# Layer 1's attention as an unrolled pipeline of products on halves of the array, with products without use in three pauses

## The edit

Layer 1's attention is written out image by image in periods, as layer 0's is. The contraction of 192 is cut into three slices of 64 rows; one half of the array's rows takes the query weights and the other the key weights, each with the slices in another order (values: the first and the last six heads). Scores of two heads run on the two row halves, weighted values of two heads on two column halves. Biases are added by VectorE when it empties the banks, and VectorE takes over the copy of the weighted values from ScalarE. Three units of four heads share one pair of score banks. Four jobs of the shared expert stand in the last period, where two stood behind it. `idle_products` writes to a bank that nobody reads: 24 products ahead of layer 0's attention, and 32 ahead of each layer's experts.

```diff
+PERIODS1 = range(-1, B + 1)
+EARLY1 = (0, 1, 2, 3)
...
+        wqk3 = sb("wqk3", [128, 3, 768])
+        wv3 = sb("wv3", [128, 3, 384])
...
+            def idle_products(n):
+                for _ in range(n):
+                    mm(ps[0:P, 7, 0:G * P], ident_b[:, :], mask_b[:, 0:G, :])
...
+            def attention1():
...
+                def project_qk(b, j):
+                    pe.wait_ge(m.xT, b + 1)
+                    if JOBS1[f"qk{j}", b] > 1:
+                        pe.wait_ge(m.proj_used, JOBS1[f"qk{j}", b] - 1)
+                    for n in range(3):
+                        col = (3 * j + n) * 128
+                        for k in range(3):
+                            for w in range(2):
+                                r = slice(DH * w, DH * w + DH)
+                                x_ = mm(ps[:, PROJECT + w, n * N:(n + 1) * N], wqk3[r, k, col:col + 128], xT3[b % 2][r, k, :], k == 0, k == 2)
+                    x_.then_inc(m.proj_full, 1)
+                def project_v(b, s):
+                    pe.wait_ge(m.proj_used, JOBS1[f"v{s}", b] - 1)
+                    for k in range(3):
+                        for w in range(2):
+                            r = slice(DH * w, DH * w + DH)
+                            x_ = mm(ps[0:P, PROJECT + w, 0:384], xT3[b % 2][r, k, s * P:(s + 1) * P], wv3[r, k, :], k == 0, k == 2)
+                    x_.then_inc(m.proj_full, 1)
+                def scores(b, u):
+                    pe.wait_ge(m.proj_used, JOBS1["qk1" if u else "qk0", b])
+                    if UNITS * b + u:
+                        pe.wait_ge(m.e_made, UNITS * b + u)
...
+                    for c_ in range(2):
+                        q_, k_ = ((x[(2 * b + (2 * u + c_) // 3) % 3])[:, (2 * u + c_) % 3, :] for x in (qs, ks))
+                        for s in range(2):
+                            for w in range(2):
+                                r = slice(DH * w, DH * w + DH)
+                                x_ = mm(ps[0:P, SCORES + w, c_ * HW:(c_ + 1) * HW][:, E_of(s)], q_[r, s * P:(s + 1) * P], k_[r, 0:(s + 1) * P],
+                                        False, True)
+                    x_.then_inc(m.s_full, 1)
...
+                def values(b, j):
+                    x = HEAD_PAIRS * b + j
+                    pe.wait_ge(m.eT_copied, x + 1)
...
+                    at = (j % 3) * N
+                    for kc, lo in ((0, 0), (1, P)):
+                        for w in range(2):
+                            h = 2 * j + w
+                            x_ = mm(ps[DH * w:DH * w + DH, OUT, at + lo:at + N], V[b % 2][:, kc, h * DH:(h + 1) * DH],
+                                    ET[j % 2][:, w, (0, N)[kc]:(N, HW)[kc]], kc == 0 and j % 3 == 0, kc == 1)
+                    x_.then_inc(m.pv, 1)
...
+                    for p in PERIODS1:
...
+                        if here:
+                            scores(p, 0)
+                        if last_:
+                            turn_pair(p - 1, 4)
+                            turn_pair(p - 1, 5)
+                        if p == B:
...
+                            shared_up(1, 0)
+                            shared_up(1, 1)
+                        if here:
+                            project_v(p, 1)
+                        if last_:
+                            values(p - 1, 4)
+                            values(p - 1, 5)
+                        if next_:
+                            project_qk(p + 1, 0)
+                        if here:
+                            scores(p, 1)
+                            turn_pair(p, 0)
+                            turn_pair(p, 1)
+                        if p == B:
+                            shared_up(1, 2)
+                        if last_:
+                            out_project(p - 1)
+                        if here:
+                            values(p, 0)
+                            values(p, 1)
+                            scores(p, 2)
+                            turn_pair(p, 2)
+                            turn_pair(p, 3)
+                        if next_:
+                            project_qk(p + 1, 1)
...
                 pe.wait_ge(m.gu_used, BEFORE * c.sch)
                 pe.wait_ge(m.d_used, 4 * BEFORE)
+                pe.wait_ge(m.rows, 2)
+                idle_products(32)
                 turn(0, 0, 0, True)
...
             pe.wait_ge(tk_done, 4)
+            pe.wait_ge(const_made, MADE)
+            idle_products(24)
...
+                def take_qk(b, j):
+                    dve.wait_ge(m.proj_full, JOBS1[f"qk{j}", b])
+                    for w, dst in ((0, qs), (1, ks)):
+                        x_ = nc.vector.tensor_tensor(dst[(2 * b + j) % 3], ps[:, PROJECT + w, 0:3 * N].rearrange("p (k n) -> p k n", k=3),
+                                                     bias[:, 6 * w + 3 * j:6 * w + 3 * j + 3].unsqueeze(2).to_broadcast([128, 3, N]), ALU.add)
+                    x_.then_inc(m.proj_used, 1)
...
```

More of the change, by code:

```diff
@@ L110 @@
 QUAD, PS_O, PS_X, PS_Q, PS_K = 0, 4, 5, 6, 7
+SCORES, PROJECT, TURNED, OUT, ONE = 0, 2, 4, 6, 7
+DH = 64
+UNITS, HEAD_PAIRS = 3, 6
+HW = P + N
 MADE = 17
@@ L124 @@
 EARLY = {B: (0, 1), B + 1: (2, 3)}
+PERIODS1 = range(-1, B + 1)
+EARLY1 = (0, 1, 2, 3)
+JOBS1 = count([e for p in PERIODS1 for e in (("v1", p), ("qk0", p + 1), ("qk1", p + 1), ("v0", p + 1)) if valid(e[1])])
+RESID1 = count([("bias", 0)] + [e for p in PERIODS1 for e in (("add", p - 1), ("bias", p + 2)) if valid(e[1])])
 QUADS = count([e for p in PERIODS for e in (("S", p + 1, 0), ("T", p, 0), ("S", p + 1, 1), ("T", p, 1)) if valid(e[1])])
@@ L171, in build @@
         rstd = sb("rstd", [P, 2])
-        xn = sb("xn", [P, 2, D])
-        xT = sb("xT", [KC + 1, 2, N])
+        xn3 = sb("xn3", [P, 2, 256])
+        xn = xn3[:, :, 0:D]
+        xT3 = [sb(f"xT3_{u}", [128, 3, N]) for u in range(2)]
+        xT = xT3[0][0:KC + 1, 0:2, :]
         stats2 = sb("stats2", [P, 2, 6])
@@ L182, in build @@
         V = [sb(f"V{u}", [P, 2, 768]) for u in range(2)]
[L183 to L186, removed]
+        top = sb("top", [P, 8])
+        nb = sb("nb", [P, 8])
+        sums = sb("sums", [P, 2, 8])
+        rsum = sb("rsum", [P, 2, 8])
         Ex = [sb(f"Ex{i}", [P, 2, G, N]) for i in range(2)]
-        ET = [sb(f"ET{i}", [P, 2, N]) for i in range(2)]
+        ET = [sb(f"ET{i}", [P, 2, HW]) for i in range(2)]
+        Es = [x[:, :, :, :].rearrange("p s h k -> p (s h k)").rearrange("p (a c n) -> p a c n", a=2, c=2) for x in Ex]
         OT = sb("OT", [128, 6, N])
@@ L194, in build @@
         tops = ET[0][:, :, 0:128]
+        E_of = lambda s: (slice(0, P), slice(P, HW))[s]
         O_raw, O_norm = OT[:, 0:3, :], OT[:, 3:6, :]
@@ L563, in scores @@
[L563 to L629, removed]
-                    if g_scores is not None and c.causal:
-                        scores(b_scores, g_scores, 0, first_scores)
-                    if g_scores in (0, 2) and not c.causal:
-                        scores_of_two(b_scores, g_scores, 0, first_scores)
-                    values(b, x, first, u)
-                    turn_head(b, x + 2, first)
-                    values(b, x + 1, first, u)
-                    if g == PAIRS - 1:
-                        values(b, x + 2, first, u)
-                    if g_scores is not None and c.causal:
-                        scores(b_scores, g_scores, 1, first_scores)
-                    if g_scores in (0, 2) and not c.causal:
-                        scores_of_two(b_scores, g_scores, 1, first_scores)
-                    if g < PAIRS - 1:
-                        values(b, x + 2, first, u)
@@ new lines, in turn_pair @@
+                def turn_pair(b, j):
+                    x = HEAD_PAIRS * b + j
+                    pe.wait_ge(m.e_norm, UNITS * b + j // 2 + 1)
+                    if x >= 2:
+                        pe.wait_ge(m.eT_copied, x - 1)
+                    e_ = Es[(UNITS * b + j // 2) % 2][:, :, j % 2, :]
+                    for w in range(2):
+                        at = w * HW
+                        for to, s, k in ((0, 0, 0), (P, 1, 0), (2 * P, 1, 1)):
+                            x_ = nc.tensor.transpose(ps[0:P, TURNED + j % 2, at + to:at + to + P], e_[:, w, E_of(s)][:, k * P:(k + 1) * P], ident[0:P, 0:P])
+                    x_.then_inc(m.eT_full, 1)
@@ new lines, in values @@
+                def values(b, j):
+                    x = HEAD_PAIRS * b + j
+                    pe.wait_ge(m.eT_copied, x + 1)
+                    pe.wait_ge(m.proj_used, JOBS1["v1", b])
+                    if j % 3 == 0 and x:
+                        pe.wait_ge(m.o_copied, x // 3)
+                    at = (j % 3) * N
+                    for kc, lo in ((0, 0), (1, P)):
+                        for w in range(2):
+                            h = 2 * j + w
+                            x_ = mm(ps[DH * w:DH * w + DH, OUT, at + lo:at + N], V[b % 2][:, kc, h * DH:(h + 1) * DH],
```

(227 more changed lines are left out.)

346 lines of the change are left out of this document (62 added, 284 removed).

## The program it belongs to

```python
h = h + L0_attn(layernorm(h)); h = h + L0_ffn(layernorm(h))
h = h + L1_attn(layernorm(h)); h = h + L1_ffn(layernorm(h))

def L1_attn(x):                                   # x: (8, 164, 192)
    q = einsum('bsd,hde->bshe', x, W_Q) + b_Q     # h = 12, e = 64
    k = einsum('bsd,hde->bshe', x, W_K) + b_K
    v = einsum('bsd,hde->bshe', x, W_V) + b_V
    s = einsum('bqhe,bkhe->bhqk', q, k) / 8
    s = where(tril, s, -inf)
    z = einsum('bkhe,bhqk->bqhe', v, softmax(s))
    return einsum('bqhe,hed->bqd', z, W_O) + b_O

def ffn(x):    # top-2 of 16 (layer 0) or 8 (layer 1) experts, and a shared expert
    ...
```

## Where the time went without the edit

| what | value |
|---|---|
| median of 3 runs | 891.79 us (888.49 to 900.41) |
| profiled execution, its own time | 889.8 us |
| profiled execution, its span | 887.8 us |
| TensorE busy | 818.6 us (92%) |
| VectorE busy | 422.7 us (48%) |
| ScalarE busy | 279.2 us (31%) |
| GpSimd busy | 207.0 us (23%) |
| chain that ended last | PE 79%, DVE 8%, issue 4%, DMA 4%, ACT 2%, POOL 1% |

### One profiled run, no edit

The page is one execution under the profiler, slowest core; times in us unless marked ns, Lnnn a source line. Parts: engine busy times, 40 slices in busy tenths (PEclk is TensorE's granted clock), DMA queues, the critical chain, the costliest instruction groups (busy, mean ns, idle before and its releaser), DMA issues.

```text
span 887.8 us, 18803 instructions
## 1 busy us (share of the span) xinstructions
PE 818.6 (92%) x6618; PEld 729.9 (82%) x6618; DVE 422.7 (48%) x1084; ACT 279.2 (31%) x861; POOL 207.0 (23%) x369
## 2 busy tenths in 40 slices
PE   3789898789989999999989999999999899789998
PEld 2767776579889999999967978977877779788897
DVE  6567786448411111114565656655655516412144
ACT  2133433333222222221133443533533533123310
POOL 0111322310034444420000201202103100268610
PEclk9999999789989999999999999999999979899999
DMA  6300000016159999953030000000000000167651
GB/s 189 107 1 2 13 9 7 12 29 165 32 162 269 274 265 278 269 148 67 1 80 1 7 1 7 6 0 6 6 0 6 8 6 27 43 193 211 201 121 38
DMA packets 37691, 72.43 MB, mean 82 GB/s; under 512 B 5876, under 2 KB 25345, under 8 KB 37348
## 3 DMA queue, kind: packets, MB, share of 16 engines
q1 hardware_dynamic: 25924, 46.91, 19.8%
q10 hardware_dynamic: 6720, 14.55, 5.7%
q0 software_dynamic: 4992, 10.23, 4.1%
HBM read 63.54 MB, written 8.13 MB: 81 GB/s over the span
## 4 chain that ended last, share of the span: by engine, by line
PE 79%; DVE 8%; issue 4%; DMA 4%; ACT 2%; POOL 1%; ACTq 0%; POOLq 0%; DVEq 0%
PE ps L493 74%; DMA xs<-normal_rows,from_row 3%; DVE hg L1609 3%; PE ps L622 3%; DVE ET L1581 2%; PE ps L986 1%; DVE xn L1604 1%; ACT OT L1108 1%; DMA w<-in_xp 0%; POOL xs L2018 0%; ACT w L1058 0%; ACT Ex L1200 0%; POOL carrier L2011 0%; PE ps L658 0%; PE ps L531 0%
## 5 line engine op out<-in xcount | busy, mean ns | idle before, releaser
L493 PE MATMUL ps<-xsT,w 96*128 96x128 f32 (+1 forms) x1280 | 155.1, 279 | 0.0
L493 PEld LDWEIGHTS ps<-xsT,w 96*128 96x128 f32 (+1 forms) x1280 | 150.0, 188 | 0.3
L1887 DVE TENSOR_TENSOR hg<-sg,ps 128x512 f32<-128x512 f32 (+1 forms) x52 | 29.3, 563 | 170.3 <-PE ps L493 147.8
L493 PE MATMUL ps<-xT,wqk 96*128 96x164 f32 (+1 forms) x576 | 87.4, 308 | 1.3 <-ACT xT L1187 1.3
L493 PEld LDWEIGHTS ps<-xT,wqk 96*128 96x128 f32 (+1 forms) x576 | 83.2, 192 | 5.9 <-issue 5.0
L493 PE MATMUL ps<-wd,gT 128*82 128x192 f32 x448 | 81.0, 326 | 0.3 <-ACT LG L1191 0.3
L2018 POOL DMA_INDIRECT xs<-normal_rows,from_row x52 | 50.9, 978 | 91.7 <-DVE from_row L1903 82.1
L1079 ACT ACTIVATE Ex<-ps,nb 82x82 f32<-82x82 f32 (+1 forms) x192 | 66.4, 361 | 16.8 <-DVE nb L1455 16.2
L493 PEld LDWEIGHTS ps<-wd,gT 128*82 128x82 f32 x448 | 67.5, 151 | 4.3 <-ACT LG L1191 0.4
L493 PE MATMUL ps<-kT,qT 32*82 32x164 f32 (+2 forms) x672 | 64.1, 286 | 1.9 <-ACT Ex L1200 1.2
L493 PE MATMUL ps<-ET,V 82*64 82x82 f32 (+1 forms) x384 | 62.2, 290 | 3.4 <-ACT OT L1108 3.3
(11 more groups left out here) (219 smaller groups left out, 1404.2 us busy)
## 6 DMA issues: line engine op xcount, KB each, us to landing
w<-in_we_gate SPq DMA_DIRECT2D x28, 384.0 KB, 4.5
w<-in_we_up SPq DMA_DIRECT2D x28, 384.0 KB, 4.8
w<-in_we_down ACTq DMA_DIRECT2D x28, 384.0 KB, 4.0
w<-in_we_gate SPq DMA_DIRECT2D x24, 144.0 KB, 2.4
w<-in_we_up SPq DMA_DIRECT2D x24, 144.0 KB
w<-in_we_down ACTq DMA_DIRECT2D x24, 144.0 KB
normal_rows<-xn SPq DMA_DIRECT2D x16, 120.0 KB
XN<-expert_out SPq DMA_DIRECT2D x4, 480.0 KB
```

The costliest lines, as they stand in the source:

```text
L493: return nc.tensor.matmul(o, l, r, start=start, stop=stop, skip_group_check=True)
L1887: nc.vector.tensor_tensor(hg[u][0:c.mc, 0:c.nch, :], sg[u][0:c.mc, 0:w].rearrange("p (c n) -> p c n", c=c.nch), ps[0:c.mc, 3 + u, 0:w].rea ...
```

## Expected

The prediction took TensorE, by the columns it streams, to bound layer 1's attention (busy 33.68 of 33.84 us an image). Its terms summed as 892 - 50 + 8 - 6 - 3 = 841 us, between 820 and 862.

## Measured

The changed kernel takes 836.83 us (median of 4 runs, 834.96 to 838.98), the kernel before 891.11 us beside it (4 runs, 888.49 to 900.41). The profiled execution has a span of 833.0 us, 54.8 us less than before.

The account below looks back on a forecast made before the run.

Parts of the forecast that it names:

- The mechanism: Layer 1's attention: TensorE's streamed columns count; two products on different halves side by side cut them from 15,216 to 10,512 an image.
- perfect pairs 65 us, of which 50 would come: Layer 1's attention: ideal overlap saves 8.1 us an image, 65 for eight; with imperfect overlap 50 was taken.
- New waits, 1 us an image: Layer 1's attention: the score banks are one pair, so new waits cost 1 us an image, 8 us.
- The layer's end, 6 us back: End of layer 1's attention, at clock 0.50 for 8.83 us: filling it with the shared expert's products returns 6 us.
- The products without use, about 3 us: Pauses such as the gathers of 2.95 and 2.62 us: these products hold the clock, about 3 us won.
- The rival, 940 us: Layer 1's attention: pairs run one after the other, 3,504 more columns, 6.1 us an image, 940 us; slower had chance 0.04.

## Review

### Why the prediction was right

The prediction said 841 us, 820 to 862; 836.83 was measured. The mechanism was right; two of its four terms had the wrong size, in directions that cancelled, so that coming within 5 us was in part luck. Predicted were 50 us won by the pairs, 8 lost in waits, 6 won at the layer's end and 3 by the products without use. In the two traces TensorE's busy time in the eight images fell by 65, its waits there grew by 10, the layer's end lost 3.3, and the stretches ahead of and behind layer 1's attention, where the products without use stand, gave 3.2: together 54.9.

**The main cause.** Layer 1's attention was bound by TensorE, and two products on different halves of the array stream at the same time. An image fell from 33.84 to 26.98 us, 54.9 us over eight images of the 54.8 that the span lost. With both products of a pair put on the same half, in the same order and on the same banks, the projections and scores took 11.4 us an image more, at clock 1.00 as in the changed kernel. With the halves kept but issued one after the other, the period was 33.43 us, almost what it had been. For the weighted values no run put both on one half; their rate shows the overlap, as four heads of 246 columns took 1.00 us, where 984 columns one after the other would be 1.70 at 1.73 ns. So the unrolled order, the larger units and the saved instructions are worth little by themselves here; the new cut of the contraction even costs more columns, and pays only because they overlap.

**The step that was mis-sized: perfect pairs 65 us, of which 50 would come.** The prediction counted columns at 1.73 ns, which with perfect pairs saves 8.1 us an image, 65 in all, and took off 15, since layer 0's products on quarters run at 1.27 times the ideal. TensorE's busy time fell by 33.68 - 25.56 = 8.12 us an image, 65 us in all. The loss that was taken off was about right for the pairs (15.8 us for 8,208 paired columns, 1.11 times their 14.2 us). What failed was to count the kernel before at the ideal rate: it took 24.6 us for the same work, whose 12,912 columns are 22.3 us at that rate, 1.10 times it. Above all the weighted values lost there, 0.57 us a head for 246 columns that are 0.43 us. A loss that is charged to the new form has to be looked for in the old one too.

**New waits, 1 us an image: right in size, wrong in place.** TensorE's idle time went from 0.16 to 1.42 us an image. The prediction expected it at the one pair of score banks, and TensorE never waited there in a steady image. It waits 0.91 us for VectorE to empty the projections' banks and 0.35 us for ScalarE's copy of the logits. When VectorE took the projections earlier, the wait fell to 0.35 us, 0.8 us for its copy of the weighted values came up, and the period grew by 0.3 us: it is the order of VectorE's work that TensorE meets, and one step moved doesn't free it.

**The layer's end, 6 us back: it didn't come.** The prediction had the stretch at clock 0.50 filled with products of the shared expert. Four of its jobs stand in the last period, but TensorE waits ahead of them (1.31 us for a norm, 0.86 us for a copy):

```profile
652.68 0.49 PE L640 MATMUL ps<-consts,xn 82*96 82x82 f32 x4 [1.31 <-DVE xn L1435]
...
654.61 1.09 PE L507 MATMUL ps<-ET,V 82*64 82x164 f32 x8 [0.86 <-DVE OT L1413]
```

The clock is at 0.58 and then 0.50 from 653 to 663 us, and the first of the jobs run at half speed. What lies in the attention beside the images' periods is 1.1 us longer than before, and the shared expert's block behind them, two jobs shorter, gave 2.2 us less than these jobs took.

**The products without use, about 3 us: a few us, not settled.** In the pause ahead of layer 0's experts they do what was expected: the clock stays at 1.00, and the first tile takes 3.74 us instead of 5.44. At the start it depends on the clock that they meet: in three of the six kernels traced with them they ran at 1.00 and took 2.71 us, in the three others, the changed kernel's among them, at about half of it, for 4.95 to 5.14 us, and there they held layer 0's first scores back by 3.5 to 3.8 us against the changed kernel without them. At the end of layer 0's attention a group of 44 records took 6.35 us in the changed kernel's trace, 8.0 in three other traces with the products, 9.6 in two, and 9.6 in both without; between the traces of the kernel before and the changed one that is 3.2 us, and what brings it about is open. Without them the changed kernel took 5.5 us more by medians (842.33 against 836.83, in different sessions); added alone to the kernel before, they gave a ratio of 0.9949, from 0.9896 to 1.0002.

**The rival, 940 us.** The prediction's other case was pairs that run one after the other, which would have made the kernel slower. The run with both products on one half, in projections and scores, took 1054.15 us, above even that, since the clock fell as well.

### What to carry to other kernels

Where TensorE is bound by columns and its contraction or its output fills half of the array, put two products on different halves and issue them in turn; here runs of two products a half kept the overlap (1.04 us for 1.00), runs of four lost about half of it, and runs of nine most. Count the old form's loss against the column rate before charging one to the new form, and look for new waits in the order of the engine that empties the banks, not only in their number. Products without use kept the clock up where they filled a pause (3.74 us for a tile instead of 5.44), and held work back where it was ready before they were done (3.5 us at the start).

### What the runs showed of the hardware that was not expected

A busy TensorE can lose its clock. With all products of projections and scores on one half of the rows, the granted clock was 0.50 (1.2 GHz) for about 32 of an image's 53.3 us, with TensorE busy all that time. It fell during the scores, at about 693 us, came back to 1.00 (2.4 GHz) at about 724 us, behind the start of the output projection on all 128 rows, and stayed there through the projection of queries and keys on one half from 731.5 to 736.7. It fell again at about 744.6, with the next scores. With the halves apart in projections, scores and weighted values there was such a stretch in a later image too (about 25 us at 0.50, from 638 to 663, TensorE busy throughout). In the pairs' own steady images, from 481 to 643 us, it was 1.00 throughout; in their first image the mean from 468 to 470 us was 0.62. The Trainium skill ("TensorE: Matmul & The Clock Gate", section "What's actually happening") says that the clock is set by how busy the engine has been; by the busy time of these records that doesn't hold here, and what is counted instead these runs don't tell.

A product over 64 rows took as long as one over 96 or 97: 5.21 us for 18 of 164 columns, 0.289 us each, against 6.76 us for 24 in the kernel before, 0.282 each. The Trainium skill says the same ("TensorE: Matmul & The Clock Gate", section "Why this matters for your kernels"): a short contraction gains nothing alone, the gain is in tiles that run concurrently. The trace agrees.

TensorE overlaps the halves over more than the next product: eight weighted values issued in runs of two a half took 1.04 us, issued in turn 1.00.
